# An expert block's second bias: a TensorE product of ones with bf16 parts, or a VectorE addition in fp32

## Chip, cores and metric

One core of one Trainium2 chip. The metric is the device time of one execution in microseconds, lower is better.

## What is computed

A transformer block over 16 sequences of 256 tokens, width 128 (4096 tokens): layer norm, modulation, an attention with 16 heads, then layer norm, modulation and a mixture of 8 experts, of which each token takes one. The part that matters here is the experts:

```python
router_probs = softmax(x_flat @ gate_w)
expert_idx = argmax(router_probs)
for e in range(8):
    h = gelu(x_flat @ w1[e] + b1[e])      # 128 -> 512
    y = h @ w2[e] + b2[e]                 # 512 -> 128
    out = out + where(expert_idx == e, expert_w, 0)[:, None] * y
x = x + gb * out
```

All tensors are fp32; `b2` is 8 x 128.

## The kernel before

The attention part runs in 24 software-pipelined turns, one batch entering per turn; turns 8 to 15 are a loop, the others are unrolled. At the end of each batch its tokens are scattered by GpSimd into a table in DRAM, sorted by expert.

The expert part then takes 39 tiles of 128 rows. Tiles 0 to 11 are unrolled (some of these overlap the last turns), tiles 12 to 35 run in a hardware loop of two laps of 12, tiles 36 to 38 are unrolled again. SyncE fetches each tile's rows from the table (L381). For tile j:

- TensorE transposes the rows (L1026, `transpose_rows`), ScalarE copies them out (L556), and TensorE makes the hidden part: four fp32 products against `w1_tile` (L1039, `up`), each of which shows as two passes in the trace. ScalarE applies bias and gelu (L563).
- TensorE sums four fp32 products against `w2_sb` into `y_ps` (L1050, `down`), and then one more product onto the same sum, L1052: a bf16 matrix of ones against `b2_rows`, whose first three rows hold three bf16 parts of the expert's `b2` row and whose other rows are zero. That last product signals `y_ready`.
- VectorE, in `tile`, waits for `y_ready` and for the landing of the scatter three tiles earlier, writes the row numbers (`dst_no`, L943) and then the result (`res`, L945): the product out of PSUM times the router's weight times the gate. That signals `res_done`.
- GpSimd scatters the result into the output, adding (L478, `scatter`).

VectorE also copies the first weights of tile j + 2 into one of three buffers (`weights`, L935) ahead of `tile(j)`; for that it loads the tile's expert number from SBUF into a register (L934, `value_load`). TensorE's `up(j)` waits for that copy through `w1_done`. `down(j)` waits until the result of tile j - 2 has been read out of PSUM, through `res_done`. TensorE's order is transpose j + 1, up j, down j - 1. In tiles 0 to 6 VectorE also works out the plan of the later tiles, one part a tile (`plan_late`).

`b2_rows` is made at the start: SyncE loads `b2` to `b2_in`, GpSimd clears `b2_rows` and splits `b2` in five small operations (L444 to L454), and SyncE then waits for that and moves the three parts with three DMAs (L348) ahead of its turns. TensorE waits for them (`b2_moved`) ahead of its first `down`.

Of the kernel before, what the change touches and what calls it, by code (L numbers as in the profile page):

```python
# [20 lines left out]
BF16 = mybir.dt.bfloat16  # L21
# [96 lines left out]
def adaln_block(nc, x, Wq, Wk, Wv, Wu, Wo, gate_w, w1, b1, w2, b2, c, wmod, out):  # L118
# [5 lines left out]
    with ctx:  # L124
        def sb(name, shape, dt=F32):
            return ctx.enter_context(nc.sbuf_tensor(name, shape, dt))
# [29 lines left out]
        b2_in = sb("b2_in", [EXPERTS, D])  # L156
        b2_rest = sb("b2_rest", [EXPERTS, 2, D])
        b2_part = sb("b2_part", [EXPERTS, 3, D], BF16)
        b2_rows = sb("b2_rows", [P, EXPERTS * D], BF16)
# [82 lines left out]
        actT = sb("actT", [P, TRI, FF])  # L242
        res = sb("res", [P, TRI, D])
# [27 lines left out]
        experts_loaded, b2_moved = sem("experts_loaded"), sem("b2_moved")  # L271
# [6 lines left out]
        b2_step, b1T_ready, b1T_done = sem("b2_step"), sem("b1T_ready"), sem("b1T_done")  # L278
# [30 lines left out]
        y_ready, res_done = sem("y_ready"), sem("res_done")  # L309
# [11 lines left out]
        def _(sp):  # L321
# [13 lines left out]
            sp.dma_start(b2_in[:, :], b2).then_inc(b2_loaded, 16)  # L335
# [9 lines left out]

            sp.wait_ge(b2_step, 6)
            for n in range(3):
                sp.dma_start(b2_rows[n:n + 1, :].rearrange("o (e f) -> o e f", e=EXPERTS),  # L348
                             b2_part[:, n, :]).then_inc(b2_moved, 16)

            def turn(t):
                if t.live(5):

                    b, s = t.b(5), t.slot(5)
                    sp.wait_ge(x2_done, b + 1)
                    sp.dma_start(out_b[bass.ds(b, 1)].rearrange("o p t d -> p (o t) d"), x2_sb[:, s, :, :]).then_inc(x2_stored[s], 16)
                    if not (isinstance(b, int) and b < RING):
                        sp.wait_ge(h2_done, b - RING + 1)
                    sp.dma_start(modB[:, s:s + 1, :], mod_dram[bass.ds(b, 1), D:3 * D].partition_broadcast(P)).then_inc(mod_spread[s], 16)
                if t.live(6):  # L360

                    b, s = t.b(6), t.slot(6)
                    if not (isinstance(b, int) and b < RING):
                        sp.wait_ge(scattered[s], 16 * (T * t.lap(6) + 1))
                    sp.dma_start(rows[:, s, :, ROW_G:ROW_G + D],
                                 mod_dram[bass.ds(b, 1), 3 * D:4 * D].partition_broadcast(P).to_broadcast([P, T, D])
                                 ).then_inc(gate_put[s], 16)
                    if t.loop is not None:
                        load_expert(t.b(8))
                if at(t, FETCH_TURN):  # L370
                    for s in range(RING):
                        sp.wait_ge(scattered[s], 16 * (T * len(range(s, EARLY_BATCHES, RING)) + 1))
                    sp.wait_ge(plan_done, 1)
                if t.loop is None and t.first >= FETCH_TURN:
                    for j in range((t.first - FETCH_TURN) * FETCHES, min((t.first - FETCH_TURN + 1) * FETCHES, EARLY)):
                        fetch(j, j)
# [27 lines left out]
        def _(pool):  # L404
# [38 lines left out]

            nc.gpsimd.memset(b2_rows[:, :], 0.0).then_inc(b2_step, 1)  # L444
            pool.wait_ge(b2_loaded, 16)
            nc.gpsimd.tensor_copy(b2_part[:, 0, :], b2_in[:, :]).then_inc(b2_step, 1)
            pool.wait_ge(b2_step, 2)
            nc.gpsimd.tensor_tensor(b2_rest[:, 0, :], b2_in[:, :], b2_part[:, 0, :], ALU.subtract).then_inc(b2_step, 1)
            pool.wait_ge(b2_step, 3)
            nc.gpsimd.tensor_copy(b2_part[:, 1, :], b2_rest[:, 0, :]).then_inc(b2_step, 1)  # L450
            pool.wait_ge(b2_step, 4)
            nc.gpsimd.tensor_tensor(b2_rest[:, 1, :], b2_rest[:, 0, :], b2_part[:, 1, :], ALU.subtract).then_inc(b2_step, 1)
            pool.wait_ge(b2_step, 5)
            nc.gpsimd.tensor_copy(b2_part[:, 2, :], b2_rest[:, 1, :]).then_inc(b2_step, 1)  # L454

# [201 lines left out]
        def _(dve):  # L657
# [279 lines left out]
            def tile(j, k, s, lap):  # L937

                got_j = got[:, k, :]
                dve.wait_ge(y_ready, j + 1)  # L940
                if not (isinstance(j, int) and j < TRI):
                    dve.wait_ge(stored[s], 16 * lap)
                nc.vector.tensor_tensor(dst_no[:, s:s + 1], got_j[:, ROW_TOK:ROW_TOK + 1], skip[:, bass.ds(j, 1)],  # L943
                                        ALU.add).then_inc(dst_done, 1)
                nc.vector.scalar_tensor_tensor(out=res[:, s, :], in0=y_ps[:, k % PAIR, :], scalar=got_j[:, ROW_W:ROW_W + 1],  # L945
# [53 lines left out]
        def _(pe):  # L999
# [42 lines left out]
            def down(j, k, s):  # L1042
# [3 lines left out]
                if not (isinstance(j, int) and j < PAIR):  # L1046
                    pe.wait_ge(res_done, j - PAIR + 1)
                y = y_ps[:, k % PAIR, :]
                for ch in range(CH):
                    nc.tensor.matmul(y, actT[:, s, ch * P:(ch + 1) * P], w2_sb[:, bass.ds(e * FF + ch * D, D)], start=(ch == 0), stop=False)  # L1050

                nc.tensor.matmul(y, ones[:, :], b2_rows[:, bass.ds(e * D, D)], start=False, stop=True).then_inc(y_ready, 1)  # L1052
# [100 lines left out]
            pe.wait_ge(b2_moved, 48)  # L1153
# [42 lines left out]
```

## Time and profile before

| | |
|---|---|
| median of 3 runs | 221.93 us (221.5 to 224.15) |
| profiled execution: its time, its span | 222.52 us, 220.0 us |
| TensorE busy | 179.8 us (82%) |
| VectorE busy | 148.5 us (68%) |
| ScalarE busy | 138.9 us (63%) |
| GpSimd busy | 142.4 us (65%) |
| scatters L478 | 39, mean 1579 ns |
| bias products L1052 | 39, 219 ns each |

In the profile PE is TensorE's products, PEld its weight loads, DVE VectorE, ACT ScalarE, POOL GpSimd, SP SyncE. Times are microseconds from the start of the span unless marked ns. A row of the timeline is: start, duration, engine, line, operation, output and input, count, and in brackets the idle time of the engine ahead of it and what ended it. Products are pipelined, so the duration of one is longer than the distance to the next. "issue" is time for which the profile shows no releaser. Register and branch instructions are not counted as busy; a q behind an engine's name marks those that its sequencer handles alone.

### The profile page before, as it was taken

The numbers are of one execution on the slowest core, as the hardware profiler recorded it, in microseconds if no ns is written. First come the engines' busy times: TensorE is split into PE (matmuls) and PEld (weight loads), VectorE is DVE, ScalarE is ACT, GpSimd is POOL, SyncE is SP. The second block draws the span as 40 slices with busy tenths as digits, with TensorE's granted clock in tenths as the row PEclk, the third lists the DMA queues.
The fourth block names the chain that finished last, engine by engine and source line by source line (L and its number), as shares of the span: only waits on it lengthen the run. The fifth ranks groups of instructions, "written<-read, shape, count | busy, mean of one in ns | idle before, by whom it ended". The sixth has DMA issues, their size and how long they took to land.

```text
span 220.0 us, 6238 instructions
## 1 busy us (share of the span) xinstructions
PE 179.8 (82%) x1279; PEld 153.3 (70%) x1280; DVE 148.5 (68%) x812; ACT 138.9 (63%) x445; POOL 142.4 (65%) x172
## 2 busy tenths in 40 slices
PE   0988968988898888888763499999999999999900
PEld 0544646766676666677652399999999999999800
DVE  1686899899999999999999737664344434444300
ACT  2337667877788888986636457756656756766500
POOL 7212743457676666777784857888778768777850
PEclk9999999999999999999755559999999999999995
DMA  5516993228936988785766673457765646533200
GB/s 164 164 36 131 296 162 75 70 81 196 200 104 207 212 226 192 171 228 115 118 134 132 193 194 99 40 85 137 139 133 91 94 88 104 63 28 26 22 1 0
DMA packets 32872, 27.24 MB, mean 124 GB/s; under 512 B 4232, under 2 KB 30400, under 8 KB 32848
## 3 DMA queue, kind: packets, MB, share of 16 engines
q1 hardware_dynamic: 25088, 19.45, 38.9%
q0 software_dynamic: 7472, 7.39, 18.0%
q8 instruction: 8, 0.13, 0.2%
q10 hardware_dynamic: 288, 0.13, 0.2%
q14 instruction: 16, 0.13, 0.2%
HBM read 17.44 MB, written 9.97 MB: 125 GB/s over the span
## 4 chain that ended last, share of the span: by engine, by line
PE 42%; DVE 32%; issue 13%; POOL 3%; ACT 2%; DMA 2%; DVEq 2%; SPq 0%; POOLq 0%
PE ps L1039 17%; PE ps L1050 15%; PE ps L1026 2%; DVE top_no L786 2%; DMA wmod_sb<-in_L_wmod_dram 2%; DVE err L734 2%; DVE shift L860 2%; POOL out_dram L478 2%; DVE mean_var L877 1%; DVE st L807 1%; DVE silu_u L795 1%; DVE guess L732 1%; DVE err L737 1%; DVE st L863 1%; DVE mean_var L823 1%
## 5 line engine op out<-in xcount | busy, mean ns | idle before, releaser
L478 POOL DMA_INDIRECT out_dram<-res,dst_no x39 | 61.6, 1579 | 15.5 <-issue 12.0
L563 ACT ACTIVATE actT<-ps,b1T 128x128 f32<-128x128 f32 x156 | 44.7, 367 | 26.2 <-PE ps L1039 25.7
L1039 PE MATMUL ps<-tT,w_tile 128*128 128x128 f32 x312 | 43.3, 284 | 0.4 <-DVE w_tile L935 0.3
L1050 PE MATMUL ps<-w_sb,actT 128*128 x312 | 42.2, 278 | 0.5 <-DVE res L945 0.5
L522 POOL DMA_INDIRECT row_table<-rows,row_no x32 | 31.9, 998 | 15.4 <-DVE row_no L867 5.2
L1039 PEld LDWEIGHTS ps<-tT,w_tile 128*128 128x128 f32 x312 | 39.7, 200 | 1.1 <-issue 0.7
L1050 PEld LDWEIGHTS ps<-w_sb,actT 128*128 128x128 f32 x312 | 38.2, 193 | 1.0 <-issue 0.7
L488 POOL TENSOR_TENSOR gain<-silu_u,inv 128x256 f32<-128x256 f32 x16 | 10.0, 627 | 26.3 <-DVE inv L746 26.3
L935 DVE COPY w_tile<-w_sb 128x512 f32 x36 | 15.8, 438 | 16.4 <-issue 14.5
L943 DVE TENSOR_TENSOR dst_no<-got,skip 128x1 uint32<-128x1 f32 x39 | 6.2, 160 | 25.0 <-PE ps L1052 20.5
L581 ACT ACTIVATE xn<-x_sb,shift,inv 128x128 f32<-128x128 f32 (+1 forms) x32 | 14.0, 488 | 6.4 <-DVE shift L860 6.3
L1089 PE MATMUL ps<-wkvuT,hT 128*128 128x384 f32 x32 | 15.0, 551 | 3.2 <-DVE silu_u L795 1.6
L606 ACT ACTIVATE xn<-x_sb,shift,inv 128x128 f32<-128x128 f32 x32 | 14.2, 506 | 3.6 <-DVE shift L860 3.6
L872 DVE TENSOR_TENSOR gated<-att_sb,gain 128x256 f32<-128x256 f32 x16 | 14.6, 915 | 1.6 <-POOL gain L488 1.6
L1125 PEld LDWEIGHTS ps<-gate_sb,h2T 128*128 128x128 f32 x64 | 10.9, 224 | 7.0 <-issue 4.2
L1125 PE MATMUL ps<-gate_sb,h2T 128*128 128x8 f32 x64 | 10.1, 267 | 6.0 <-DVE ends L844 6.0
L1131 PE MATMUL ps<-ident,gated 128*128 128x128 f32 x32 | 7.2, 308 | 9.5 <-DVE gated L872 9.5
L627 ACT ACTIVATE h2T<-ps,modT 128x256 f32<-128x256 f32 x16 | 9.0, 561 | 7.4 <-PE ps L1094 7.3
L1114 PE MATMUL ps<-wkvuT,hT 128*128 128x384 f32 x32 | 13.7, 510 | 0.0
L945 DVE SCALAR_TENSOR_TENSOR res<-ps,got 128x128 f32<-128x128 f32 x39 | 13.4, 344 | 0.0
L556 ACT ACTIVATE tT<-ps 128x128 f32<-128x128 f32 x39 | 11.3, 289 | 2.5 <-PE ps L1026 2.5
L506 POOL TENSOR_TENSOR h_part<-xn,modB 128x256 f32<-128x256 f32 x16 | 11.6, 726 | 0.1
(179 smaller groups left out, 426.5 us busy)
## 6 DMA issues: line engine op xcount, KB each, us to landing
got<-row_table SPq DMA_DIRECT2D x39, 129.0 KB, 2.3
w_sb<-in_L_ffn_w_dram SPq DMA_DIRECT2D x16, 256.0 KB
out_dram<-x_sb SPq DMA_DIRECT2D x16, 128.0 KB, 4.3
modB<-mod_rows SPq DMA_DIRECT2D x16, 128.0 KB, 4.7
rows<-mod_rows SPq DMA_DIRECT2D x16, 128.0 KB, 5.9
row_table<-got POOLq DMA_DIRECT2D x4, 258.0 KB, 6.9
gateB<-mod_rows SPq DMA_DIRECT2D x4, 256.0 KB, 6.2
x_sb<-in_L_attn_x_dram SPq DMA_DIRECT2D x1, 1024.0 KB, 12.0
```

Source lines behind the costliest of these rows:

```text
L478: nc.gpsimd.indirect_dma_start(out=out_rows, out_offset=bass.IndirectOffsetOnAxis(ap=dst_no[:, s:s + 1], axis=0), in_=res[:, s, :], in_off ...
L522: nc.gpsimd.indirect_dma_start(out=table, out_offset=bass.IndirectOffsetOnAxis(ap=row_no[:, s, n:n + 1], axis=0), in_=rows[:, s, n, :].bit ...
L563: last = nc.scalar.activation(actT[:, s, ch * P:(ch + 1) * P], hid_ps[:, k % PAIR, ch * P:(ch + 1) * P], ACT.Gelu, bias=b1T[:, bass.ds(e * ...
L581: nc.scalar.activation(xn[:, s % PAIR, n, :], x_sb[:, bass.ds(b, 1), n, :].rearrange("p o d -> p (o d)"), ACT.Identity, scale=inv[:, ip, L ...
L606: nc.scalar.activation(xn2[:, s % PAIR, n, :], x2_sb[:, s, n, :], ACT.Identity, scale=inv[:, ip, LN2_LO + n:LN2_LO + n + 1], bias=shift[:, ...
L872: nc.vector.tensor_tensor(gated[:, s4 % PAIR, :, :].rearrange("p t d -> p (t d)"), att_sb[:, s4 % PAIR, :], gain[:, s4 % PAIR, :, :].rearr ...
L935: nc.vector.tensor_copy(w1_tile[:, s, :], w1_sb[:, bass.ds(e * FF, FF)]).then_inc(w1_done, 1)
L1039: last = nc.tensor.matmul(hid_ps[:, k % PAIR, ch * P:(ch + 1) * P], w1_tile[:, s, ch * P:(ch + 1) * P], tT[:, s, :], start=True, stop=True)
L1050: nc.tensor.matmul(y, actT[:, s, ch * P:(ch + 1) * P], w2_sb[:, bass.ds(e * FF + ch * D, D)], start=(ch == 0), stop=False)
L1089: nc.tensor.matmul(kvu_ps[:, 0, :], hT[:, s % PAIR, 0:P], wkvuT[:, :], start=True, stop=True)
L1114: nc.tensor.matmul(kvu_ps[:, 1, :], hT[:, s % PAIR, P:2 * P], wkvuT[:, :], start=True, stop=True).then_inc(kvu_ready, 1)
L1125: last = nc.tensor.matmul(logit_ps[:, n, :], h2T[:, s % PAIR, n * P:(n + 1) * P], gate_sb[:, :], start=True, stop=True)
```

## The change

The three bf16 parts, the small tensors that make them, GpSimd's operations, the three DMAs and the product L1052 go. `b2_rows` becomes fp32, 128 partitions of all eight bias rows, filled by one spreading DMA that SyncE issues at the end of turn 16. VectorE, in `tile`, loads the expert number of the tile into a register, waits for `y_ready`, adds the bias to the product on its way out of PSUM into a new tile `y_sb` (two buffers), signalling `y_done`; the result L945 then reads `y_sb` and waits for `y_done`. `down(j)` waits for `y_done` of tile j - 2 in place of `res_done`. The last of the four products signals `y_ready`.

```diff
-        b2_in = sb("b2_in", [EXPERTS, D])
-        b2_rest = sb("b2_rest", [EXPERTS, 2, D])
-        b2_part = sb("b2_part", [EXPERTS, 3, D], BF16)
-        b2_rows = sb("b2_rows", [P, EXPERTS * D], BF16)
+        b2_rows = sb("b2_rows", [P, EXPERTS * D])
+        y_sb = sb("y_sb", [P, PAIR, D])
...
-            sp.dma_start(b2_in[:, :], b2).then_inc(b2_loaded, 16)
...
-            sp.wait_ge(b2_step, 6)
-            for n in range(3):
-                sp.dma_start(b2_rows[n:n + 1, :].rearrange("o (e f) -> o e f", e=EXPERTS),
-                             b2_part[:, n, :]).then_inc(b2_moved, 16)
...
+                if at(t, 2 * STEPS):
+                    sp.dma_start(b2_rows[:, :].rearrange("p (e d) -> p e d", e=EXPERTS), b2.partition_broadcast(P)).then_inc(b2_loaded, 16)
...
-            nc.gpsimd.memset(b2_rows[:, :], 0.0).then_inc(b2_step, 1)
-            pool.wait_ge(b2_loaded, 16)
-            nc.gpsimd.tensor_copy(b2_part[:, 0, :], b2_in[:, :]).then_inc(b2_step, 1)
...
             def tile(j, k, s, lap):
                 got_j = got[:, k, :]
+                e = dve.value_load(expert_i[0:1, bass.ds(j, 1)], min_val=0, max_val=EXPERTS - 1)
                 dve.wait_ge(y_ready, j + 1)
+                if isinstance(j, int) and j == 0:
+                    dve.wait_ge(b2_loaded, 16)
+                nc.vector.tensor_tensor(y_sb[:, k % PAIR, :], y_ps[:, k % PAIR, :], b2_rows[:, bass.ds(e * D, D)], ALU.add).then_inc(y_done, 1)
                 if not (isinstance(j, int) and j < TRI):
                     dve.wait_ge(stored[s], 16 * lap)
                 nc.vector.tensor_tensor(dst_no[:, s:s + 1], got_j[:, ROW_TOK:ROW_TOK + 1], skip[:, bass.ds(j, 1)],
                                         ALU.add).then_inc(dst_done, 1)
-                nc.vector.scalar_tensor_tensor(out=res[:, s, :], in0=y_ps[:, k % PAIR, :], scalar=got_j[:, ROW_W:ROW_W + 1],
+                dve.wait_ge(y_done, j + 1)
+                nc.vector.scalar_tensor_tensor(out=res[:, s, :], in0=y_sb[:, k % PAIR, :], scalar=got_j[:, ROW_W:ROW_W + 1],
                                                in1=got_j[:, ROW_G:ROW_G + D], op0=ALU.mult, op1=ALU.mult).then_inc(res_done, 1)
...
             def down(j, k, s):
-                    pe.wait_ge(res_done, j - PAIR + 1)
+                    pe.wait_ge(y_done, j - PAIR + 1)
...
-                    nc.tensor.matmul(y, actT[:, s, ch * P:(ch + 1) * P], w2_sb[:, bass.ds(e * FF + ch * D, D)], start=(ch == 0), stop=False)
-
-                nc.tensor.matmul(y, ones[:, :], b2_rows[:, bass.ds(e * D, D)], start=False, stop=True).then_inc(y_ready, 1)
+                    last = nc.tensor.matmul(y, actT[:, s, ch * P:(ch + 1) * P], w2_sb[:, bass.ds(e * FF + ch * D, D)], start=(ch == 0), stop=(ch == CH - 1))
+                last.then_inc(y_ready, 1)
...
-            pe.wait_ge(b2_moved, 48)
```

## Rows read from the trace of the kernel before

**Rows 1.** Busy time by stretch, loop of the experts: stretch, length, engines' busy time, clock.
```profile
157.00:205.00 48.00, 47.70 (x429) 46.91 (x429) 20.52 (x73) 31.19 (x119) 37.64 (x25) 1.00 0.52 80
```
**Rows 2.** Timeline, TensorE, around the bias product of two tiles.
```profile
203.21 0.10 PEld L1052 LDWEIGHTS ps<-b_rows,ones 128*128 128x128 bf16 x1
...
203.32 0.14 PEld L1026 LDWEIGHTS ps<-ident,got 128*128 128x128 f32 x1
...
205.17 0.10 PEld L1052 LDWEIGHTS ps<-b_rows,ones 128*128 128x128 bf16 x1
```
**Rows 3.** Timeline, VectorE, one looped tile up to the next copy.
```profile
195.82 0.16 DVE L943 TENSOR_TENSOR dst_no<-got,skip 128x1 uint32<-128x1 f32 x1 [0.54 <-PE ps L1052]
195.90 0.34 DVE L945 SCALAR_TENSOR_TENSOR res<-ps,got 128x128 f32<-128x128 f32 x1
196.72 0.43 DVE L935 COPY w_tile<-w_sb 128x512 f32 x1 [0.47 <-issue]
```
**Rows 4.** Instructions of line 934: count, min/median/max ns, first and last start.
```profile
L934 DVEq TENSOR_LOAD <-expert_i x36: 301/305/547, 131.6 to 203.9; - x36
```
**Rows 5.** Groups by line, VectorE, 157 to 205 us: busy, mean ns, idle before.
```profile
L943 DVE TENSOR_TENSOR dst_no<-got,skip 128x1 uint32<-128x1 f32 x24 | 3.8, 160 | 15.1 <-PE ps L1052 13.9 <-DMA out_dram<-res,dst_no 1.2
```
**Rows 6.** Timeline, VectorE, in the attention part: a PSUM operand, two dependent operations.
```profile
17.75 0.28 DVE L816 TENSOR_TENSOR kv_sb<-ps,head_mask 128x128 f32<-128x128 f32 x1
...
20.59 0.20 DVE L734 TENSOR_TENSOR err<-guess 128x36 f32<-128x36 f32 x1
...
20.82 0.20 DVE L737 SCALAR_TENSOR_TENSOR err<-err,nrm 128x36 f32<-128x36 f32 x1
```
**Rows 7.** Timeline, VectorE, unrolled tiles: tile 0, tile 1, tile 6, tile 11.
```profile
132.56 0.43 DVE L935 COPY w_tile<-w_sb 128x512 f32 x1 [0.85 <-issue]
...
132.97 0.34 DVE L945 SCALAR_TENSOR_TENSOR res<-ps,got 128x128 f32<-128x128 f32 x1
...
133.82 0.23 DVE L892 TENSOR_TENSOR upto_t<-upto,tiles_i 128x64 f32<-128x64 f32 x1
...
134.62 0.34 DVE L945 SCALAR_TENSOR_TENSOR res<-ps,got 128x128 f32<-128x128 f32 x1
...
135.88 0.43 DVE L935 COPY w_tile<-w_sb 128x512 f32 x1 [0.41 <-PE ps L1039]
...
144.88 0.34 DVE L945 SCALAR_TENSOR_TENSOR res<-ps,got 128x128 f32<-128x128 f32 x1
...
146.41 0.43 DVE L935 COPY w_tile<-w_sb 128x512 f32 x1 [0.44 <-issue]
...
155.77 0.34 DVE L945 SCALAR_TENSOR_TENSOR res<-ps,got 128x128 f32<-128x128 f32 x1
```
**Rows 8.** Timeline, VectorE: end of the first lap, result of tile 35.
```profile
179.86 0.34 DVE L945 SCALAR_TENSOR_TENSOR res<-ps,got 128x128 f32<-128x128 f32 x1
...
181.18 0.43 DVE L935 COPY w_tile<-w_sb 128x512 f32 x1 [0.97 <-PE ps L1039]
...
203.74 0.34 DVE L945 SCALAR_TENSOR_TENSOR res<-ps,got 128x128 f32<-128x128 f32 x1
```
**Rows 9.** Timeline, GpSimd: the scatter of tile 11 and the last one.
```profile
156.96 1.66 POOL L478 DMA_INDIRECT out_dram<-res,dst_no  x1 [0.81 <-DVE res L945]
...
210.57 1.56 POOL L478 DMA_INDIRECT out_dram<-res,dst_no  x1 [0.30 <-issue]
```
**Rows 10.** Timeline, TensorE: the last tile's products.
```profile
205.33 1.11 PE L1039 MATMUL ps<-tT,w_tile 128*128 128x128 f32 x8
...
207.86 1.15 PE L1050 MATMUL ps<-w_sb,actT 128*128 x8 [0.47 <-DVE res L945]
```
**Rows 11.** Timeline, GpSimd: its first product with the gates.
```profile
18.68 1.26 POOL L467 TENSOR_TENSOR wo_gate<-woT,gateB 128x512 f32<-128x512 f32 x1 [6.75 <-DMA gateB<-mod_rows]
```
**Rows 12.** DMA issues by line: count, KB each, us from issue to landing.
```profile
gateB<-mod_rows SPq DMA_DIRECT2D x4, 256.0 KB, 6.2
```
**Rows 13.** Busy time by stretch, in the attention part; columns as in rows 1.
```profile
100.00:105.00 5.00, 4.24 (x31) 3.38 (x31) 4.93 (x31) 3.89 (x13) 3.80 (x6) 1.00 0.49 101
```

More of the change, by code:

```diff
@@ L270, in adaln_block @@
         gate_loaded, b1_loaded, b2_loaded = sem("gate_loaded"), sem("b1_loaded"), sem("b2_loaded")
-        experts_loaded, b2_moved = sem("experts_loaded"), sem("b2_moved")
+        experts_loaded = sem("experts_loaded")
         x_loaded = [sem(f"x_loaded{b}") for b in X_FIRST]
@@ L277, in adaln_block @@
         consts = sem("consts")
-        b2_step, b1T_ready, b1T_done = sem("b2_step"), sem("b1T_ready"), sem("b1T_done")
+        b1T_ready, b1T_done = sem("b1T_ready"), sem("b1T_done")
         wT_ready, wT_done = sem("wT_ready"), sem("wT_done")
@@ L308, in adaln_block @@
         hid_ready, actT_done = sem("hid_ready"), sem("actT_done")
-        y_ready, res_done = sem("y_ready"), sem("res_done")
+        y_ready, y_done, res_done = sem("y_ready"), sem("y_done"), sem("res_done")
         dst_done = sem("dst_done")
@@ L442, in _ @@
                            allow_small_or_imprecise_dtypes=True).then_inc(consts, 1)
-            nc.gpsimd.memset(b2_rows[:, :], 0.0).then_inc(b2_step, 1)
-            pool.wait_ge(b2_loaded, 16)
-            nc.gpsimd.tensor_copy(b2_part[:, 0, :], b2_in[:, :]).then_inc(b2_step, 1)
[L447 to L454, printed above, removed]
             def clear_table():
```

## Prediction

> **What bounds the kernel now.** I read the granted clock and the chain that ended last first, then busy time by stretch, then the timeline of the expert stage tile by tile. The attention part ends near 131 us. From there 39 expert tiles run, and the reader is to see that TensorE is almost never idle in them: 47.70 of 48.00 us at full clock [rows 1]. One tile there takes 1.96 us: from the load of one bias product (L1052) to the next is 203.21 to 205.17, and the bias product itself holds TensorE for 0.11 us, from its own weight load to that of the next transpose [rows 2]. So the change can take at most 39 x 0.11 = 4.3 us off TensorE.
>
> Two other engines stand close behind. GpSimd issues one scatter per tile, 1.56 us each, and its shortest gap is 0.30 [rows 9]: it can't go below 1.86 us a tile, against 1.96 - 0.11 = 1.85 for TensorE without L1052. VectorE is busy only 20.52 of the 48.00 us [rows 1], but its time is not all in its busy rows. For each tile it copies the next weights (L935), then computes a row number (L943), then the result (L945), and between L945 and the next L935 it stands for 0.47 us behind nothing that the profile shows as a releaser [rows 3]. That time is its sequencer's: the register load of the expert number, 0.305 us [rows 4], and the register steps behind it. What VectorE really has free is its wait ahead of L943: 15.1 us over the 24 looped tiles, 0.63 us a tile [rows 5]. This number decides the case.
>
> **Removed.** L1052 goes: 0.11 us a tile on TensorE, on the path as long as TensorE is the bound. GpSimd's splitting of the bias into three parts and its clearing of the rows, three small DMAs and SyncE's wait for them go from the first 25 us. They are worth nothing: GpSimd's first product there waited 6.75 us for the gates' DMA, long behind the splitting [rows 11]. If that cover were gone, the splitting's few operations of 0.3 to 0.4 us would be worth a microsecond at most.
>
> **Moved.** The bias now comes in one 512 KB DMA on SyncE's queue in turn 16, near 95 us. The four gate spreads, 256 KB each, took 6.2 us to land [rows 12]; twice that, some 12 us, is before 110, and the first use is at 133. Behind it on SyncE's queue stand the next turn's stores and spreads, which are used two turns (11 us) later. I cost it at nothing; if a spread came late the loss would be one wait of 1 to 2 us, once.
>
> **Added to VectorE, per looped tile.** I follow the engine around one tile.
> - From the weight copy to the new addition: a second register load of the same kind now stands in front. L945 to L935, which holds exactly one such load, takes 195.90 to 196.72 = 0.82 [rows 3]. I take 0.86, one dispatch step more, since here the sequencer starts at the copy itself; bounds 0.80 and 0.95 (the waits for `y_ready` as separate register steps).
> - From the addition to L945: the addition costs 0.28 by the nearest row, a VectorE product of 128x128 with one operand in PSUM (L816); then L945 waits for the addition's semaphore. Such a link of two dependent operations leaves 0.03 between end and start (20.59 + 0.20 to 20.82) [rows 6]. L943 fits between. With a little register work in the loop: 0.35; bounds 0.31 and 0.45.
> - From L945 to the next copy: 0.82, plus a step because L945 no longer queues behind L943: 0.86; bounds 0.82 and 0.90.
>
> Sum: 0.86 + 0.35 + 0.86 = 2.07 us a tile, bounds 1.93 and 2.30. Before, the same engine needed 2.00 - 0.63 = 1.37. So the added 0.70 is more than the 0.63 that were free, and VectorE becomes the bound: TensorE then waits at each L1039 for `w1_done`, which is given two tiles ahead by a VectorE that runs at 2.07.
>
> Two rules of the Trainium skill price these steps otherwise. The row shows the register load at 0.305 us, 36 times [rows 4]. The page DMA: Bandwidth & Descriptors (Latency and other measured facts) gives a floor of about 600 ns for such a load; by it the loop would be 24 x 0.3 = 7 us longer. The trace does not agree, and I go by the row. The page VectorE: DVE Perf Modes (The DRAIN you can't avoid) says that a semaphore between chained VectorE operations costs nothing extra. The rows show 0.03 of a gap with one and an overlap of 0.08 without (L943 to L945, 195.82 + 0.16 to 195.90) [rows 3, 6]; by the page the loop would be 24 x 0.11 = 2.6 us shorter, by the rows it is as summed.
>
> **The stage, summed.** Before, the result of tile 0 starts at 132.97 and that of tile 11 at 155.77 [rows 7, 8].
> - Head, unrolled, where waits are folded into instructions: load to operation 0.75, addition to L945 0.33. Tile 0: the copy-to-result time grows from 0.41 to 1.08, so its result starts at 133.7. The planning behind it takes 0.85 (132.97 to 133.82), then 0.75 + 0.33: tile 1 at 135.6. Six more planning parts lie between a result and the next copy, the first 134.62 to 135.88 (1.27), the last 144.88 to 146.41 (1.53), together 6.7; each is followed by 0.75 + 0.33. Tile 7 starts at 135.6 + 6.7 + 6 x 1.08 = 148.8. Four plain tiles at 0.74 + 1.08 = 1.82 follow: tile 11 at 156.1, 0.3 later than before. It is so little because VectorE waited for TensorE and for landings there, waits that the added work now fills.
> - Loop, 24 tiles: 24 x 2.07 = 49.7, and the branch between laps, which VectorE now pays in full: 0.5 (179.86 to 181.18 is 1.32 where 0.82 is usual), and 0.2 taken for the entry, where nothing branches back. So 50.4 against 203.74 - 155.77 = 47.97: result 35 at 206.5, 2.7 later.
> - Tail: last copy at +0.85, done +0.43, TensorE's last L1039 at +0.1, that is 207.9. From it to the last L1050 is 205.33 to 207.86 = 2.53 [rows 10]; 1.05 more until the product can be read: 211.5. Result at +0.33, its end at +0.34, then 0.86 to the scatter (156.11 to 156.96 [rows 7, 9], where GpSimd was not behind) and 1.56: 214.6. Before, the last scatter ended at 210.57 + 1.56 = 212.13.
>
> That is **+2.5 us**. The profiled execution took 222.52 (span 220.0), so 225.0 by its own time; it stood 0.6 above the median of the runs, 221.93. Predicted: **224.4 us**, +1.1%.
>
> **Rivals.**
> - A, VectorE stays hidden. If its loads overlap more than I think and its loop is under 1.86, GpSimd's 1.86 is the bound: 24 x 1.86 + 0.7 = 45.3, 2.6 less than before, and the head about even: 219.3 us. For it: 0.47 of the copy's preparation is sequencer time that could run ahead. Against: each load already starts only when the instruction ahead of it is dispatched, and the new wait on the addition stops the sequencer once more a tile. The whole 4.3 us of L1052 is not to be had, since GpSimd allows 0.10 of the 0.11.
> - B, on the slow side of 2%: the register values of the new waits are made by instructions of their own in the loop, and the tile costs 2.25 to 2.30. From 2.15 a tile on (24 x 0.08 = 1.9 more) the loss passes 2%, 4.4 us; at 2.25 it is 24 x 0.18 = 4.3 more than forecast, 228.7 us. For it: L943 in the loop already has register steps in front of it.
> - C, the clock: TensorE would be busy 1.85 of 2.07, 89%. From 100 to 105 us it was busy 4.24 of 5.00, 85%, at full clock [rows 13]. Were it to fall to half, TensorE's 1.85 would be 3.7: 24 x 1.6 = 39 us, 263 us. Nothing points there.
>
> **Chances.** Forecast 0.60, A 0.11, B 0.26, C 0.02, other 0.01. About 2%, 4.4 us, is what a measurement of this kernel can tell from no change. Faster by over 2% needs under 217.5, which only A with a good tail and the head's waits gone could give: 0.04. Slower by over 2% (over 226.4): B and C, 0.28. The rest, 0.68, within. The forecast's own range is 222 to 226.5; with A's 219.3 mostly left out and B's lower half taken in, the range is 220.5 to 228.0.
>
> **What would show it.** In the profile after: no L1052, and TensorE's period without it 1.85 only where it doesn't wait; L1039 waiting for VectorE's L935 in most looped tiles; VectorE's period at 2.07 with hardly any wait for `y_ready` ahead of the addition; an addition of 0.28; GpSimd's scatters released by L945 and not back to back; twice as many register loads on VectorE, 0.30 each. If VectorE still waits for TensorE ahead of the addition, the sum of its loop was too high and A holds; if its period is above 2.15, B. A late bias DMA would show as a wait in turns 17 to 19.

## The result, and the profile after

The changed kernel takes 225.45 us (median of 12 runs, 224.57 to 226.32) against 222.06 us of the kernel before (12 runs): ratio 1.0135, 95% interval 1.0104 to 1.0165. It is slower by 1 to 1.7%, within 2%. Ratios are not quotients of the medians given and leave out slow runs, those over 1.5% above the fastest of their kernel: four of the twelve of experiment 6's second kernel (the other eight have a median of 223.22 us), elsewhere one at most. The profiled execution took 225.71 us with a span of 224.0 us, 4.0 more than the span before.

In the page's groups of the changed kernel the copies (L916, before L935), the new addition (L925) and the result (L931, before L945) now stand like this; L459 is the scatter:

```profile
L459 POOL DMA_INDIRECT out_dram<-res,dst_no x39 | 60.9, 1562 | 20.3 <-issue 15.0
...
L916 DVE COPY w_tile<-w_sb 128x512 f32 x36 | 15.4, 427 | 16.6 <-PE ps L1025 11.5
...
L925 DVE TENSOR_TENSOR y_sb<-ps,b_rows 128x128 f32<-128x128 f32 x39 | 11.4, 292 | 18.4 <-PE ps L1036 15.3
...
L931 DVE SCALAR_TENSOR_TENSOR res<-y_sb,got 128x128 f32<-128x128 f32 x39 | 13.7, 352 | 0.0
```

The two register loads of a tile (instructions of lines 915 and 921: count, min/median/max ns, first and last start):

```profile
L921 DVEq TENSOR_LOAD <-expert_i x39: 298/301/395, 132.4 to 211.5; - x39
...
L915 DVEq TENSOR_LOAD <-expert_i x36: 298/304/545, 131.4 to 207.7; - x36
```

Busy time by stretch of the expert loop (length; PE, PEld, DVE, ACT, POOL; clock), which answers to [rows 1]:

```profile
157.00:205.00 48.00, 46.92 (x389) 45.16 (x388) 25.35 (x92) 29.91 (x114) 35.51 (x24) 1.00 0.52 81
```

VectorE rose from 20.52 to 25.35 us and GpSimd fell from 37.64 to 35.51. TensorE still looks nearly full, 46.92 after 47.70, but did 389 products and not 429; some 24 of the 40 are the removed ones, the rest is about one tile less.

The results of tiles 0, 11 and 35, which answer to [rows 7, 8], and the last scatter, from VectorE's and GpSimd's timelines:

```profile
133.92 0.35 DVE L931 SCALAR_TENSOR_TENSOR res<-y_sb,got 128x128 f32<-128x128 f32 x1
...
157.09 0.35 DVE L931 SCALAR_TENSOR_TENSOR res<-y_sb,got 128x128 f32<-128x128 f32 x1
...
207.48 0.35 DVE L931 SCALAR_TENSOR_TENSOR res<-y_sb,got 128x128 f32<-128x128 f32 x1
```

```profile
214.54 1.56 POOL L459 DMA_INDIRECT out_dram<-res,dst_no  x1 [0.30 <-issue]
```

So of the 4.0 us, 1.3 are lost up to tile 11 (157.09 against 155.77), 2.4 in the loop (50.39 against 47.97) and 0.2 behind it (the last scatter ends at 216.10, was 212.13). Of the loop's 24 steps from result to result, 20 are at 2.00 us on average, and four are longer (2.83, 2.29, 2.63, 2.64, together 10.39). Before, 20 were at 1.91, with four of 2.34 to 2.54; the 1.91 holds short steps right behind long ones, and undisturbed steps are at 1.96. These splits come from one execution each. The loop's length is steady over the traces of the changed kernel and its near relatives below (50.39, and 50.27, 50.28 and 50.12 in experiments 1, 4 and 5); the start of tile 11's result is not (157.09, and 155.76, 156.53 and 157.76), so how much is lost ahead of the loop is less certain than the 2.4 in it.

What sets the 2.00 is seen only with both engines side by side. VectorE in two looped tiles:

```profile
188.33 0.43 DVE L916 COPY w_tile<-w_sb 128x512 f32 x1 [0.49 <-PE ps L1025]
189.15 0.29 DVE L925 TENSOR_TENSOR y_sb<-ps,b_rows 128x128 f32<-128x128 f32 x1 [0.39 <-PE ps L1036]
189.36 0.15 DVE L928 TENSOR_TENSOR dst_no<-got,skip 128x1 uint32<-128x1 f32 x1
189.48 0.35 DVE L931 SCALAR_TENSOR_TENSOR res<-y_sb,got 128x128 f32<-128x128 f32 x1
190.31 0.43 DVE L916 COPY w_tile<-w_sb 128x512 f32 x1 [0.48 <-PE ps L1025]
191.17 0.29 DVE L925 TENSOR_TENSOR y_sb<-ps,b_rows 128x128 f32<-128x128 f32 x1 [0.43 <-PE ps L1036]
191.38 0.16 DVE L928 TENSOR_TENSOR dst_no<-got,skip 128x1 uint32<-128x1 f32 x1
191.50 0.35 DVE L931 SCALAR_TENSOR_TENSOR res<-y_sb,got 128x128 f32<-128x128 f32 x1
192.33 0.43 DVE L916 COPY w_tile<-w_sb 128x512 f32 x1 [0.48 <-PE ps L1025]
```

TensorE in the same time (L1012 transposes rows, L1025 is `up`, L1036 `down`; the first row holds only the last four of that product's eight passes):

```profile
188.39 0.61 PE L1036 MATMUL ps<-w_sb,actT 128*128 x4
188.84 0.27 PE L1012 MATMUL ps<-ident,got 128*128 128x128 f32 x1
188.95 1.08 PE L1025 MATMUL ps<-tT,w_tile 128*128 128x128 f32 x8
189.87 1.15 PE L1036 MATMUL ps<-w_sb,actT 128*128 x8
190.86 0.27 PE L1012 MATMUL ps<-ident,got 128*128 128x128 f32 x1
190.97 1.06 PE L1025 MATMUL ps<-tT,w_tile 128*128 128x128 f32 x8
```

Follow one chain. The copy that ends at 188.33 + 0.43 = 188.76 is for tile j + 2. Right behind it `up(j + 2)` starts (188.95), then `down(j + 1)` (189.87), whose product ends at 191.02. VectorE's addition of tile j + 1 starts 0.15 later (191.17), then come its row number, its result, the register load, and the copy for tile j + 4, which ends at 192.33 + 0.43 = 192.76. That copy releases `up(j + 4)`. So the two engines wait for each other in a ring of two tiles: 2.26 us on TensorE and 1.74 on VectorE, 4.00 in all, 2.00 a tile. The copy at 190.31 belongs to the same ring for the odd tiles. The idle time ahead of a copy is the register load and its steps, though its row names L1025: the copy at 190.31 fills the buffer that `up(j)` read, two `up` products before the one that runs then.

TensorE's wait for a copy stands in the trace too, as an instruction of its sequencer ahead of `up` (L1023, before L1037) that is recorded when the wait is met. In the changed kernel's loop 21 of the 22 recorded ones are met 0.04 us behind a copy's end. In the kernel before it is 21 of 23: there, too, TensorE's sequencer went on only when VectorE's copy was done, but its lead was longer. From the met wait to the first product of `up` 0.42 us passed there (median), against 0.16 in the changed kernel. The kernel before has dense products with that lead; no row of busy or idle time shows how little it is. This ring was not in the prediction. It came out of the experiments, which began with the theory that VectorE's own round sets the tile.

### The profile page after: what moved, and what is told of

It reads as the page before. It is cut to its first block, busy times and chain, and to the rows that moved or that the text cites. A ratio compares the mean times of both kernels' runs of the same rounds, so it can differ in the third digit from the quotient of the medians.

```text
span 224.0 us, 6283 instructions
## 1 busy us (share of the span) xinstructions
PE 180.8 (81%) x1240; PEld 153.1 (68%) x1241; DVE 158.5 (71%) x851; ACT 139.2 (62%) x445; POOL 139.3 (62%) x166
## 4 chain that ended last, share of the span: by engine, by line
DVE 35%; PE 30%; issue 16%; DMA 4%; POOL 4%; DVEq 3%; ACT 3%; POOLq 0%; SPq 0%; ACTq 0%
PE ps L1025 13%; PE ps L1036 10%; POOL out_dram L459 3%; DMA out_dram<-res,dst_no 2%; DVE top_no L767 2%; DVE err L715 2%; DMA wmod_sb<-in_L_wmod_dram 2%; DVE shift L841 2%; DVE silu_u L776 2%; DVE mean_var L858 2%; DVE guess L713 1%; DVE st L788 1%; DVE err L718 1%; DVE st L844 1%; DVE place L821 1%
## 5 line engine op out<-in xcount | busy, mean ns | idle before, releaser
L459 POOL DMA_INDIRECT out_dram<-res,dst_no x39 | 60.9, 1562 | 20.3 <-issue 15.0
L1025 PE MATMUL ps<-tT,w_tile 128*128 128x128 f32 x312 | 44.0, 287 | 2.9 <-DVE w_tile L916 2.1
L1036 PE MATMUL ps<-w_sb,actT 128*128 x312 | 44.1, 284 | 0.6 <-DVE y_sb L925 0.5
L1025 PEld LDWEIGHTS ps<-tT,w_tile 128*128 128x128 f32 x312 | 39.4, 199 | 4.8 <-ACT tT L537 3.5
L1036 PEld LDWEIGHTS ps<-w_sb,actT 128*128 128x128 f32 x312 | 37.9, 191 | 1.7 <-issue 1.1
L916 DVE COPY w_tile<-w_sb 128x512 f32 x36 | 15.4, 427 | 16.6 <-PE ps L1025 11.5
L925 DVE TENSOR_TENSOR y_sb<-ps,b_rows 128x128 f32<-128x128 f32 x39 | 11.4, 292 | 18.4 <-PE ps L1036 15.3
L931 DVE SCALAR_TENSOR_TENSOR res<-y_sb,got 128x128 f32<-128x128 f32 x39 | 13.7, 352 | 0.0
L448 POOL TENSOR_TENSOR wo_gate<-woT,gateB 128x512 f32<-128x512 f32 x4 | 5.1, 1272 | 13.6 <-DMA gateB<-mod_rows 13.6
```

The lines of the kernel that those rows point to most:

```text
L459: nc.gpsimd.indirect_dma_start(out=out_rows, out_offset=bass.IndirectOffsetOnAxis(ap=dst_no[:, s:s + 1], axis=0), in_=res[:, s, :], in_off ...
L916: nc.vector.tensor_copy(w1_tile[:, s, :], w1_sb[:, bass.ds(e * FF, FF)]).then_inc(w1_done, 1)
L931: nc.vector.scalar_tensor_tensor(out=res[:, s, :], in0=y_sb[:, k % PAIR, :], scalar=got_j[:, ROW_W:ROW_W + 1], in1=got_j[:, ROW_G:ROW_G + ...
L1025: last = nc.tensor.matmul(hid_ps[:, k % PAIR, ch * P:(ch + 1) * P], w1_tile[:, s, ch * P:(ch + 1) * P], tT[:, s, :], start=True, stop=True)
L1036: last = nc.tensor.matmul(y, actT[:, s, ch * P:(ch + 1) * P], w2_sb[:, bass.ds(e * FF + ch * D, D)], start=(ch == 0), stop=(ch == CH - 1))
```

## Experiments

Ratios are to the kernel before, run on the same chip, with 95% intervals. [rows N] are those ahead of the prediction.

**1. Is it the register load?**

```diff
                 nc.vector.tensor_copy(w1_tile[:, s, :], w1_sb[:, bass.ds(e * FF, FF)]).then_inc(w1_done, 1)
+                return e
...
-            def tile(j, k, s, lap):
+            def tile(j, k, s, lap, e=None):
                 got_j = got[:, k, :]
-                e = dve.value_load(expert_i[0:1, bass.ds(j, 1)], min_val=0, max_val=EXPERTS - 1)
+                if e is None:
+                    e = dve.value_load(expert_i[0:1, bass.ds(j, 1)], min_val=0, max_val=EXPERTS - 1)
...
+                    held[k + AHEAD] = weights(j + AHEAD, (k + AHEAD) % TRI)
+                    tile(j, k, k % TRI, LOADS // TRI * lap + k // TRI, held.pop(k, None))
```

> The changed kernel, but the addition takes its bias row with the register that the copy of the same tile's weights loaded two tiles earlier; only tiles 0 to 2 and the first two tiles of a lap load it themselves. Addition, y_sb and the wait for y_done stay. Theory (the second register load fills VectorE's sequencer and sets a tile of 2.0 us): in the trace after, the addition starts 0.42 us after the copy's end; without the load it follows at once, VectorE needs about 1.6 us a tile, and TensorE is the bound again at 1.86 to 1.95: 219.5 to 222.5 us. Rival (TensorE's own waits and register load hold the tile at 2.0): 225 to 226, no change. Rival (addition and its wait are the cost, not the load): 224 or more.

224.81 us, ratio 1.011 (1.0073 to 1.0147). The plain steps stayed at 2.00. VectorE in a looped tile:

```profile
192.25 0.43 DVE L916 COPY w_tile<-w_sb 128x512 f32 x1 [0.48 <-PE ps L1028]
193.10 0.29 DVE L927 TENSOR_TENSOR y_sb<-ps,b_rows 128x128 f32<-128x128 f32 x1 [0.43 <-PE ps L1039]
193.31 0.15 DVE L930 TENSOR_TENSOR dst_no<-got,skip 128x1 uint32<-128x1 f32 x1
193.43 0.35 DVE L933 SCALAR_TENSOR_TENSOR res<-y_sb,got 128x128 f32<-128x128 f32 x1
194.27 0.43 DVE L916 COPY w_tile<-w_sb 128x512 f32 x1 [0.49 <-PE ps L1028]
```

The load between copy and addition is gone, and the addition starts as late as ever, 0.85 after the copy's start: it waits for TensorE's product. My first theory fell here, and the ring was read from this trace and then found in that of the changed kernel.

**2. The load alone.** The kernel before with the load and nothing else:

```diff
                 got_j = got[:, k, :]
+                e = dve.value_load(expert_i[0:1, bass.ds(j, 1)], min_val=0, max_val=EXPERTS - 1)
                 dve.wait_ge(y_ready, j + 1)
```

> The kernel before with a second register load of the tile's expert number in VectorE's tile, whose value nothing uses; the bias product stays. Theory: the load alone ends about 0.3 us after the copy, inside the 0.54 us for which VectorE waits for the bias product, and so costs nothing in the loop: 221.7 to 222.8 us. Rival (a second load costs its time in every tile, whatever stands behind it): 24 x 0.4 us or more, 229 to 232.

222.57 us, ratio 0.9999 (0.9956 to 1.0041): no cost is shown. In a looped tile of its trace the load and its steps end at 191.42 us and the wait for the product is met at 191.80.

**3. The product alone.** The kernel before with L1052 left out and nothing in its place, so that its output lacks the bias:

```diff
-                    nc.tensor.matmul(y, actT[:, s, ch * P:(ch + 1) * P], w2_sb[:, bass.ds(e * FF + ch * D, D)], start=(ch == 0), stop=False)
-
-                nc.tensor.matmul(y, ones[:, :], b2_rows[:, bass.ds(e * D, D)], start=False, stop=True).then_inc(y_ready, 1)
+                    last = nc.tensor.matmul(y, actT[:, s, ch * P:(ch + 1) * P], w2_sb[:, bass.ds(e * FF + ch * D, D)], start=(ch == 0), stop=(ch == CH - 1))
+                last.then_inc(y_ready, 1)
```

> The kernel before with the second bias left out altogether (no product L1052, nothing in its place), so its time is the floor of what taking the product off TensorE can give. Theory (TensorE set the tile of 1.96 us, the product is 0.10 of it): 24 x 0.10 plus up to 0.5 in the unrolled tiles, 219.0 to 220.0 us. Rival (GpSimd or the landings of the scatters set the tile): 221.5 to 222.3, no change.

220.97 us, ratio 0.9926 (0.9882 to 0.9970): 1.6 us less, where I expected 2.4 to 2.9. Undisturbed steps come in a pattern of 1.79, 1.93 and 2.00, 1.91 on average, against 1.86, 1.96 and 2.06 before, 1.96: the product was worth 0.05 a tile, not 0.11. The trace before has the same, read from product to product and not from weight load to weight load:

```profile
203.32 0.22 PE L1052 MATMUL ps<-b_rows,ones 128*128 x1
203.37 0.28 PE L1026 MATMUL ps<-ident,got 128*128 128x128 f32 x1
```

**4. The other semaphore.** `down` waits for `res_done` again:

```diff
-                    pe.wait_ge(y_done, j - PAIR + 1)
+                    pe.wait_ge(res_done, j - PAIR + 1)
```

> The changed kernel, but down(j) waits for the result of tile j - 2 (res_done), as before, in place of its addition (y_done). Theory (VectorE sets the tile; down(j) starts a whole tile after either signal): no change, 225.0 to 226.0 us. Rival (the release of PSUM holds TensorE): 0.3 us and more in each tile, above 229.

225.81 us, ratio 1.0149 (1.0069 to 1.0230): no change is shown, as expected (four runs, a wide interval), and the rival's 229 us and more did not come.

**5. The moved transfer.** The spreading of `b2` is issued ahead of SyncE's wait for the modulation at the start:

```diff
+            sp.dma_start(b2_rows[:, :].rearrange("p (e d) -> p e d", e=EXPERTS), b2.partition_broadcast(P)).then_inc(b2_loaded, 16)
             sp.wait_ge(mod_done, 2)
...
-                if at(t, 2 * STEPS):
-                    sp.dma_start(b2_rows[:, :].rearrange("p (e d) -> p e d", e=EXPERTS), b2.partition_broadcast(P)).then_inc(b2_loaded, 16)
```

> The changed kernel with the spreading of b2 issued at the start, ahead of SyncE's wait for the modulation, in place of the end of turn 16. Theory (the moved transfer costs nothing, VectorE and its ring with TensorE set the tiles): no change, 224.8 to 226.0 us. Rival (the transfer at 94.7 us delays the last turns, and the later first tiles are its work): the part ahead of the experts returns 0.5 us or more, 224.5 or less.

225.38 us, ratio 1.0101 (1.0037 to 1.0166). The interval holds that of the changed kernel, so no effect is shown; with four runs, a microsecond either way isn't excluded.

**6. Open the ring.** With the copy one tile earlier the ring has three tiles for the same two legs. Three kernels, the first that of experiment 1, the second the changed kernel, the third the kernel before, each with this one line:

```diff
-AHEAD = 2
+AHEAD = 3
```

> The kernel of e1 (addition with the register of the copy) with AHEAD = 3 in place of 2: the first weights of tile j + 3 are copied ahead of tile j, into the buffer that tile j's own hidden product has just left. New theory: e1 was held by a ring over two tiles: w1_done of tile j + 2, its hidden product, the second product of tile j + 1, y_ready, addition, result, register load, copy for tile j + 4, w1_done; its two legs in e1's trace are 2.28 us on TensorE and 1.73 us on VectorE, 4.01 for two tiles or 2.005 each. With the copy one tile earlier the ring has three tiles for the same legs, 1.34 each, so TensorE's 17 passes of 0.112 us set the tile, 1.90: 24 x 0.10 = 2.4 us less than e1, 220.5 to 222.5 us, about as the kernel without a bias (220.97). Rival (GpSimd, the landings or TensorE's own waits hold 2.0): no change, 224.5 to 225.5.

222.78 us, ratio 0.9987 (0.9953 to 1.0021).

> The changed kernel with AHEAD = 3 alone, both register loads kept. New theory: the ring is opened, but VectorE's own round (copy to addition 0.85, to the result 0.33, to the next copy 0.83) still makes 2.0 a tile: 224.5 to 226.0 us, no change. Rival (only the ring held the changed kernel; VectorE's loads run ahead of its waits): 220.5 to 222.5.

224.15 us, ratio 1.0028 (0.9985 to 1.0071).

> The kernel before with AHEAD = 3. New theory: TensorE is dense at 1.96 a tile there, the ring (about 3.8 us for two tiles) is just within that, and opening it gives nothing: 221.8 to 222.6 us. Rival (the ring costs the kernel before something too): 0.5 us or more off, 221.5 or less; then what e6 gains is owed to AHEAD and not to the change.

220.22 us, ratio 0.9899 (0.9850 to 0.9948).

Opening the ring takes 1.2% off experiment 1 and 1.1% off the changed kernel, with nothing taken off either engine. The first came out 0.3 us above its range, the second between its theory and its rival. In the second of them VectorE's own round shows at last, since for some tiles the product is there in time. Between 191.48 and 193.41 it waits for nobody but its own sequencer (the addition's idle time is "issue"):

```profile
191.48 0.43 DVE L916 COPY w_tile<-w_sb 128x512 f32 x1 [0.48 <-PE ps L1025]
192.25 0.29 DVE L925 TENSOR_TENSOR y_sb<-ps,b_rows 128x128 f32<-128x128 f32 x1 [0.34 <-issue]
192.46 0.15 DVE L928 TENSOR_TENSOR dst_no<-got,skip 128x1 uint32<-128x1 f32 x1
192.58 0.35 DVE L931 SCALAR_TENSOR_TENSOR res<-y_sb,got 128x128 f32<-128x128 f32 x1
193.41 0.43 DVE L916 COPY w_tile<-w_sb 128x512 f32 x1 [0.49 <-PE ps L1025]
```

That is 0.77 + 0.33 + 0.83 = 1.93 us, close enough under the ring's 2.00 that the two are easily taken for each other. 21 of the 22 recorded waits of TensorE for a copy are still met 0.04 us behind its end here, now because VectorE's round is the longer. So the rival of this second kernel was half right: the ring held the changed kernel, but not it alone.

The third missed its expectation. The kernel before gains 1.0% as well, though its plain steps stay at 1.96. VectorE waits for late scatters as before (2.3 us in the loop, 1.2 before), but TensorE no longer stops for it: of its 23 recorded waits for a copy none is met 0.03 to 0.05 us behind a copy's end, where 21 were, and the lead from the met wait to the product is 0.78 us (median), where it was 0.42. In the loop its busy time (behind the length) is the whole stretch:

```profile
157.00:205.00 48.00, 48.00 (x441) 47.57 (x439) 20.09 (x71) 32.04 (x122) 38.80 (x26) 1.00 0.54 83
```

In that trace the loop is 46.69 us instead of 47.97, with two long steps (2.21, 2.33) in place of four. So what opening the ring brings is not owed to the change, and seen against this kernel the changed one is still 1.3% behind (1.0028 / 0.9899).

**7. The addition alone.** The kernel before, product kept, with an addition of zeros put between product and result, first with AHEAD = 2, then 3:

```diff
+                nc.vector.tensor_tensor(y_sb[:, k % PAIR, :], y_ps[:, k % PAIR, :], no_row[:, :], ALU.add).then_inc(y_done, 1)
...
-                nc.vector.scalar_tensor_tensor(out=res[:, s, :], in0=y_ps[:, k % PAIR, :], scalar=got_j[:, ROW_W:ROW_W + 1],
+                dve.wait_ge(y_done, j + 1)
+                nc.vector.scalar_tensor_tensor(out=res[:, s, :], in0=y_sb[:, k % PAIR, :], scalar=got_j[:, ROW_W:ROW_W + 1],
```

> The kernel before, its bias product kept, with the addition alone put on VectorE: y_sb = y_ps + a row of zeros, no register load, and the result reads y_sb behind y_done. Ring theory: the legs for two tiles in the trace before are 2.38 us on TensorE (w1_done 195.28 to the bias product's end 197.66) and 1.45 us on VectorE (product 195.70 to the copy's end 197.14), 3.82 against the 3.92 of two dense tiles; the addition makes it 4.15, or 2.08 a tile: 24 x 0.12 = 2.9 us and up to 1 us in the unrolled tiles, 225 to 227 us. Rival (VectorE's busy time or its own round is what counts; its own round here is about 1.6): no change, 221.8 to 223.

223.47 us, ratio 1.0053 (1.0022 to 1.0083).

> The kernel of e9 with AHEAD = 3. Ring theory: the same work with the ring opened to three tiles (4.15 / 3 = 1.38) leaves TensorE's 1.96, so the addition is hidden: at the time of the kernel before with AHEAD = 3, 219.5 to 221.5 us. Rival (the addition costs by itself): 3 us more, 222.5 to 224.

220.38 us, ratio 0.9900 (0.9856 to 0.9944).

With the ring closed the addition costs 0.5%, with the ring open nothing that can be measured (0.9900 beside 0.9899). VectorE does the same work in both, so its busy time is not the cause. The size was off by more than half, as the ring's legs before were read too long: in the trace of this kernel they are shorter. VectorE and TensorE there (L938 copies, L944 adds, L1059 is the bias product):

```profile
190.70 0.43 DVE L938 COPY w_tile<-w_sb 128x512 f32 x1 [0.48 <-PE ps L1046]
191.51 0.29 DVE L944 TENSOR_TENSOR y_sb<-ps,no_row 128x128 f32<-128x128 f32 x1 [0.38 <-PE ps L1059]
...
193.49 0.29 DVE L944 TENSOR_TENSOR y_sb<-ps,no_row 128x128 f32<-128x128 f32 x1 [0.40 <-PE ps L1059]
...
194.66 0.43 DVE L938 COPY w_tile<-w_sb 128x512 f32 x1 [0.49 <-PE ps L1046]
```

```profile
191.25 0.22 PE L1059 MATMUL ps<-b_rows,ones 128*128 x1
...
192.32 1.08 PE L1057 MATMUL ps<-w_sb,actT 128*128 x8
193.24 0.22 PE L1059 MATMUL ps<-b_rows,ones 128*128 x1
```

Copy's end 191.13 to the product's end 193.46 is 2.33; from there to the next copy's end, 195.09, is 1.63: 3.96, or 1.98 a tile, just over the 1.96 of dense products. TensorE's leg is 0.07 longer than in the changed kernel, which has no bias product. VectorE's is 0.11 shorter, because the addition starts 0.03 after the product, not 0.15. The lead from the met wait for a copy to the first product of `up` lies between those of the two kernels of the comparison, at 0.28 us (median, 0.42 and 0.16).

**8. What the product is worth with the ring open.** The kernel of experiment 3 with AHEAD = 3:

> The kernel before with the second bias left out altogether and AHEAD = 3: the floor with the ring open. TensorE's passes alone make 1.90 a tile: 39 x 0.056 = 2.2 us off e8, 217 to 219 us. Rival (GpSimd, the landings of the scatters or the head set the time by then, and no kernel can gain from taking the product off TensorE): as e8, 219.8 to 220.8.

220.04 us, ratio 0.9893 (0.9852 to 0.9934), as the kernel before with AHEAD = 3. The rival holds: with the ring open, taking the product off TensorE gives nothing that can be measured. Experiment 6's first kernel shows what is next. The row numbers there (L930) wait for scatters three tiles back, and GpSimd issues them 1.86 to 1.87 us apart, with the gap of 0.30 that was the shortest before [rows 9]. VectorE's waits in its loop (us in total, times, longest), then GpSimd's timeline:

```profile
DVE dst_no L930 <- DMA out_dram<-res,dst_no: 6.9, 10, 2.0
```

```profile
174.44 1.56 POOL L459 DMA_INDIRECT out_dram<-res,dst_no  x1 [0.30 <-issue]
176.31 1.56 POOL L459 DMA_INDIRECT out_dram<-res,dst_no  x1 [0.30 <-issue]
178.17 1.55 POOL L459 DMA_INDIRECT out_dram<-res,dst_no  x1 [0.30 <-issue]
```

In the kernel before that wait was 1.2 us [rows 5].

**9. More buffers for the results.** Experiment 6's first kernel with six buffers for results and row numbers (`tile`, `scatter` and the semaphores of the landings go by OUT, the weights stay with three):

```diff
+OUT = 6
-        dst_no = sb("dst_no", [P, TRI], U32)
+        dst_no = sb("dst_no", [P, OUT], U32)
-        res = sb("res", [P, TRI, D])
+        res = sb("res", [P, OUT, D])
...
-                tile(j, j, j % TRI, j // TRI, held.pop(j, None))
+                tile(j, j, j % OUT, j // OUT, held.pop(j, None))
```

> The kernel of e6 (no bias product, addition with the copy's register, AHEAD = 3) with six buffers for the results and their row numbers in place of three, so that a result waits for the scatter six tiles back. In e6's loop VectorE still stood 6.9 us for landings of scatters (1.2 us in the kernel before, 1.9 us in e10), with steps of 3.57 and 2.52 us. Theory (with the ring open and the product gone, the landings are the next bound, and they eat what the product's removal gives): those waits go and TensorE's 1.90 shows in all tiles, 218 to 220 us, at or below e8 and e10. Rival (the waits for landings cover something else that is late, such as GpSimd's own 1.56 a scatter or the part ahead of the experts): 221.5 to 223, as e6.

219.27 us, ratio 0.9892 (0.9861 to 0.9923): 1.0% below experiment 6. VectorE's wait for landings is gone from its loop, and TensorE shows steps of 1.90 (transpose to transpose):

```profile
194.32 0.27 PE L1018 MATMUL ps<-ident,got 128*128 128x128 f32 x1
194.43 1.06 PE L1031 MATMUL ps<-tT,w_tile 128*128 128x128 f32 x8
195.32 1.06 PE L1042 MATMUL ps<-w_sb,actT 128*128 x8
196.22 0.27 PE L1018 MATMUL ps<-ident,got 128*128 128x128 f32 x1
```

It is below both kernels of the comparison, but not measurably below the kernel before with AHEAD = 3 (0.9899), which is one line. Six buffers on that kernel were not tried.

## Why the prediction was right and wrong

The time, the sign and the size came out: 225.45 us for 224.4 forecast. By the profiled executions the span grew by 4.0 where 2.5 was summed, by the medians the time grew by 3.4. The mechanism was half right.

- **What failed: "VectorE becomes the bound".** VectorE's own round was forecast at 2.07, and the tile came out at 2.00; the two agree by chance. Its own round is 1.93 (experiment 6): result to copy 0.83 and addition to result 0.33 were right (0.86, 0.35), copy to addition was 0.77 and not 0.86. What sets 2.00 is the ring of two tiles. The prediction had one half of it ("TensorE then waits at each L1039 for `w1_done`, which is given two tiles ahead by a VectorE that runs at 2.07"), but did not follow the chain on: what `up` releases, when that product reaches VectorE, and what stands between it and the next copy. It compared each engine's work in a tile with the tile, and added the 0.70 to VectorE's 1.37. In a ring the free 0.63 us of [rows 5] are not all free: part of that wait is the other leg, and the prediction's own sign of being right, L1039 waiting for L935 in most tiles, was there before the change (21 of 23).
- **The removed product, 0.11 a tile, was mis-sized.** It measured 0.05 (experiment 3), 0.06 by the 1.90 of experiment 9. The distance from its weight load to the next weight load, 0.11, is not what the product takes from the next one: from product to product it is 0.05 (203.32 to 203.37). The gain was given up altogether, since in a ring bound by its legs TensorE's dense time does not count.
- **The register load was priced right and charged wrongly.** 0.301 and 0.304 us against 0.305 in [rows 4]. The Trainium skill's page DMA: Bandwidth & Descriptors (Latency and other measured facts) gives `tensor_load` a floor of about 600 ns. The load alone does not agree, at half of that; with the register steps behind it, 0.58 us pass (188.35 to 188.93 in the changed kernel). But the load lies under the copy and the wait for the product: alone it shows no cost (experiment 2), and without it the kernel doesn't get measurably faster (experiment 1).
- **Loop: 50.4 forecast, 50.39 measured, by two errors that cancel.** 24 plain steps were 1.7 less than 24 x 2.07, and the four long ones add 2.4 over plain ones where 0.7 was set for the lap's ends. The first of the four holds a wait of 0.42 us for a scatter's landing. Three of them lie at the loop's entry and at the end of its first lap (results of tiles 12, 23 and 24), as in the traces of experiments 1, 4 and 5; what lengthens them beyond that wait was not traced. What stayed lost is that no shorter step follows them, as it did before (1.48 after 2.66, for example).
- **Head and tail.** Tile 0 was forecast at 133.7 and came at 133.92, tile 7 at 148.8 and 149.14. Tiles 8 to 11 took 7.95, not 7.3, which is most of the 1.0 us by which tile 11 was later than forecast. With the ring open they still took 7.70 in the trace of experiment 6's second kernel (three steps of 1.83, one of 2.21), so by these two traces the ring accounts for 0.25 of it. The tail was 0.5 longer than forecast.
- **The tests named in the prediction** included: "If VectorE still waits for TensorE ahead of the addition, the sum of its loop was too high and A holds". It does wait, and A (219.3 us) did not come. The list had no case in which both engines wait for each other.
- **What held:** the addition at 0.29 (0.28), a gap of 0.04 behind it (189.15 + 0.29 to 189.48; the rows had 0.03), no cost of the moved transfer that could be shown (experiment 5), full clock in the loop (1.00, against rival C), 20 of the loop's 24 steps at 2.07 or less (against B, which needed 2.15 and more in each), and GpSimd's floor of 1.86. The Trainium skill's page VectorE: DVE Perf Modes (The DRAIN you can't avoid) says of its chain of copies that a semaphore behind each costs nothing extra. Here 0.04 us pass where the result waits for the addition, and the row number, which waits for no operation of VectorE's, starts 0.08 ahead of the addition's end; no run has the same two operations with and without a semaphore.

**What stays open.** Experiment 1, without the product, is 0.6% slower than the kernel with the addition and the product (1.011 and 1.0053). The traces show a ring of 2.00 against 1.98, which is 0.5 us over the loop and leaves some 0.8 us; how far longer stalls, the moved transfer and the start of the stage share it was not separated, and the two intervals overlap. In the single traces the loop differs by 1.7 us (50.27 and 48.54), but tile 11's result starts 1.4 earlier in experiment 1 (155.76 and 157.15). Nor was it separated which part of the 1.4% by which experiment 6's second kernel lies behind experiment 9 (1.0028 and 0.9892) is its extra load and which the landings.

## What to carry to other kernels

Where two engines hand work to each other in both directions, add up the chain from one semaphore all the way round and divide by the number of tiles in flight; where each engine waits for the other, the ring is the bound, not either engine's busy time. An engine with dense products can be close to that bound: look at when its sequencer's waits are met and how long ahead of its work, not only at its idle time. An operation put on the engine that has idle time is hidden only if that chain has room for it, and giving the hand-over one tile more lead is cheaper than any of the work moved: one constant brought 1.0% here, the change itself cost 1.35%. Test a cost by adding it alone to the kernel before, with the lead and without: that told the addition's own cost from the ring's.

## What the chip showed that I had not expected

In these kernels a wait costs more where the operation behind it takes its address from a register. In the changed kernel the addition, with its row chosen by a register, starts 0.15 us after the product's end (191.02 to 191.17), and the trace has a register instruction of 0.06 us between them. With a fixed row (experiment 7) it starts 0.03 after (193.46 to 193.49). On TensorE the eight passes of `down` take 1.15 us where its sequencer has just come out of the wait for `w1_done` (189.87 in the changed kernel), and 1.06 where it has a lead (195.32 in experiment 9): 0.09 us a tile that no row shows as idle time.
